# Cross-attention loop: projections set directly behind the scores and inside the products, the bound's sum inside the third product

### What is the reference?

```python
q = (Q @ Wq.T + bq).reshape(B, Sq, N_HEADS, HEAD_DIM).transpose(0, 2, 1, 3)
k = (K @ Wk.T + bk).reshape(B, Sk, N_HEADS, HEAD_DIM).transpose(0, 2, 1, 3)
v = (V @ Wv.T + bv).reshape(B, Sk, N_HEADS, HEAD_DIM).transpose(0, 2, 1, 3)
scores = jnp.einsum('bhqd,bhkd->bhqk', q, k) / jnp.sqrt(jnp.asarray(HEAD_DIM, q.dtype))
scores = scores + mask
attn = jax.nn.softmax(scores, axis=-1)
out = jnp.einsum('bhqk,bhkd->bhqd', attn, v)
out = out.transpose(0, 2, 1, 3).reshape(B, Sq, D_MODEL)
return out @ Wo.T + bo
...
x = _layernorm(x + _L0_attn_ref(...), axis=-1)
x = _layernorm(x + _L0_xattn_ref(x, ctx_1024, ctx_1024, ...), axis=-1)
x = _layernorm(x + _L0_ffn_ref(...), axis=-1)
```

### What does the change do?

In batches 1 to 14 the order becomes: scores, k1, product with k2 inside it; scores, v0, product with v1 inside; scores, v2, product with the sum inside; scores (next batch), k0, product. "Inside" is ahead of the last four of the product's 24 matmuls, the narrow ones of the third tile. VectorE takes v2 ahead of the bound, and the next k0 ahead of the evacuation of the output bank. The wait for the sum's readers (`shift_ready`) now stands ahead of k0, and the sum waits until v2 is read. Batch 0 keeps its order.

```diff
-                def product(u, j):
+                def product(u, j, within):
+
                     for i in range(UT):
                         t = UT * j + i
                         for n in range(2 * GROUPS):
+                            if i == UT - 1 and n == GROUPS:
+                                within()
...
                     n = b + 1
-                    return (((n, 1),), ((n, 2),), ((n, 3),), ((n, 4),), (), ((n, 5),), (),
-                            ((n + 1, 0),) if n + 1 < B else ())
+                    return (((n, 1),), ((n, 2),), ((n, 3),), ((n, 4),), ((n, 5),), (),
+                            ((n + 1, 0),) if n + 1 < B else (), ())
...
+                        if b > 0 and there(b + 1) and j == 3:
+                            pe.wait_ge(shift_ready, b + 2)
                         for sequence, n in planned[2 * j]:
                             project(sequence, n)
                         if not there(b + 1):
                             last_of_all(j)
-                        elif j == 2 and b > 0:
-                            pe.wait_ge(bank_read, 6 * b + 5)
-                            pe.wait_ge(terms_ready, b + 2)
-                            sum_terms()
...
-                        product(u, j)
+                        later = planned[2 * j + 1]
+
+                        def within():
+                            if b > 0 and there(b + 1) and j == 2:
+                                pe.wait_ge(bank_read, 6 * b + 6)
+                                pe.wait_ge(terms_ready, b + 2)
+                                sum_terms()
+                            for sequence, n in later if b > 0 else ():
+                                project(sequence, n)
+
+                        product(u, j, within)
...
-                        if there(b + 1) and j == 2:
-                            pe.wait_ge(shift_ready, b + 2)
-                        for sequence, n in planned[2 * j + 1]:
-                            project(sequence, n)
+                        if b == 0:
+                            if j == 2:
+                                pe.wait_ge(shift_ready, 2)
+                            for sequence, n in later:
+                                project(sequence, n)
...
-                        take_bound(b + 1, 1 - u)
-                    take_v(b, 1 - u, 2)
-                    evacuate(b, u)
-                    if there(b + 2):
-                        take_k(b + 1, u, 0)
+                    take_v(b, 1 - u, 2)
+                    if isinstance(b, int) and b == 0:
+                        evacuate(b, u)
+                        take_k(b + 1, u, 0)
+                    else:
+                        take_bound(b + 1, 1 - u)
+                        if there(b + 2):
+                            take_k(b + 1, u, 0)
+                        evacuate(b, u)
```

### What does the profiler show before the change?

One profiled execution on the slowest core, in us unless ns is written; L12 is line 12 of the kernel. 1 busy time (PEld: TensorE's weight loads), 2 busy tenths in 40 slices (PEclk: granted clock), 3 DMA queues, 4 the chain that ended last, 5 costly groups with the idle time before them and its releaser, 6 DMA issues.

```text
span 420.9 us, 17770 instructions
## 1 busy us (share of the span) xinstructions
PE 402.6 (96%) x8049; PEld 314.3 (75%) x8049; DVE 198.9 (47%) x496; ACT 257.2 (61%) x310; POOL 49.0 (12%) x62
## 2 busy tenths in 40 slices
PE   9988899999999999999999999999999999999992
PEld 5765577677677686686686686686879899999991
DVE  4587655445446446446446446444684421111114
ACT  5447656776776776776766766766685426444450
POOL 4401000000000000000000000404020024222003
PEclk9999999999999999999999999999999999999997
DMA  7600211220210210210211211013000031111001
GB/s 228 194 5 2 75 40 40 76 73 7 78 60 20 76 57 23 78 42 37 76 39 40 78 36 43 3 37 121 2 2 1 2 104 47 52 50 51 2 0 51
DMA packets 7102, 21.53 MB, mean 51 GB/s; under 512 B 1145, under 2 KB 3458, under 8 KB 7026
## 3 DMA queue, kind: packets, MB, share of 16 engines
q1 hardware_dynamic: 7026, 20.37, 14.9%
HBM read 19.91 MB, written 0.46 MB: 48 GB/s over the span
## 4 chain that ended last, share of the span: by engine, by line
PE 82%; issue 7%; DVE 5%; ACT 2%; POOL 1%; DMA 1%; POOLq 0%; ACTq 0%; DVEq 0%
PE ps L1199 20%; PE ps L1215 18%; PE ps L1053 10%; PE ps L1044 10%; PE ps L1990 8%; PE ps L1966 6%; PE ps L916 2%; ACT probs L1390 2%; PE ps L715 1%; PE ps L679 1%; DMA contexts_or_experts<-in_experts 1%; PE ps L724 1%; PE ps L659 1%; PE ps L706 1%; PE ps L1229 1%
## 5 line engine op out<-in xcount | busy, mean ns | idle before, releaser
L1390 ACT ACTIVATE probs<-ps,shift 125x896 f32<-125x896 f32 x192 | 179.5, 1006 | 79.4 <-PE ps L1199 79.4
L1199 PE MATMUL ps<-q_own,k_t 32*125 32x224 f32 x1536 | 93.1, 369 | 1.6 <-ACT probs L1390 1.6
L1199 PEld LDWEIGHTS ps<-q_own,k_t 32*125 32x125 f32 x1536 | 65.0, 181 | 38.5 <-ACT probs L1390 28.1
L1215 PEld LDWEIGHTS ps<-probs,values 125*32 125x32 f32 x3072 | 75.2, 110 | 19.0 <-issue 13.4
L1215 PE MATMUL ps<-probs,values 125*32 125x168 f32 (+1 forms) x3072 | 85.9, 260 | 0.2 <-ACT probs L1390 0.2
L2057 ACT ACTIVATE hid<-ps,b 128x512 f32<-128x512 f32 (+1 forms) x72 | 42.8, 637 | 46.5 <-PE ps L1966 46.5
L1990 PE MATMUL ps<-contexts_or_experts,hid 128*128 128x128 f32 x504 | 59.1, 275 | 1.0 <-DVE acc L2164 0.6
L1990 PEld LDWEIGHTS ps<-contexts_or_experts,hid 128*128 128x128 f32 x504 | 58.4, 192 | 1.9 <-ACT hid L2057 1.5
L1063 DVE COPY values<-ps 125x512 f32<-125x512 f32 x47 | 32.5, 692 | 45.9 <-PE ps L1053 45.1
L1053 PE MATMUL ps<-wts,contexts_or_experts 128*32 128x128 f32 (+1 forms) x1536 | 51.2, 274 | 0.5 <-DVE shift L1428 0.5
L1044 PE MATMUL ps<-contexts_or_experts,wts 128*32 128x500 f32 x384 | 49.1, 587 | 1.4 <-DVE q_t L1444 0.7
(11 more groups left out here) (161 smaller groups left out, 237.0 us busy)
## 6 DMA issues: line engine op xcount, KB each, us to landing
contexts_or_experts<-in_ctx_t SPq DMA_DIRECT2D x16, 750.0 KB, 4.3
contexts_or_experts<-in_experts SPq DMA_DIRECT2D x9, 512.0 KB, 3.5
x_and_y_cross<-in_mask SPq DMA_DIRECT2D x1, 656.2 KB, 10.7
const<-in_constants SPq DMA_DIRECT2D x1, 580.0 KB, 11.5
xt<-in_x_t SPq DMA_DIRECT2D x2, 224.0 KB, 2.8
xn<-in_x SPq DMA_DIRECT2D x1, 448.0 KB, 5.9
wts<-in_w_t SPq DMA_DIRECT2D x1, 384.0 KB, 4.8
out<-x_and_y_cross SPq DMA_DIRECT2D x1, 256.0 KB, 2.5
```

The source lines that it names most:

```text
L1199: last = nc.tensor.matmul(ps[0:KW, bank, at:at + GW], k_t[u][rows_, t * KW:(t + 1) * KW], q_own[u][rows_, :, :].rearrange("p h s -> p (h s ...
L1215: last = nc.tensor.matmul(ps[32 * g:32 * g + 32, OUT_BANK, at:at + w], values[u][0:KW, t, VC * h:VC * h + 32], probs[j % 2][0:KW, bank, fi ...
L1390: nc.scalar.activation(probs[j % 2][0:KW, 2 * pair:2 * pair + 2, :], ps[0:KW, 2 * pair:2 * pair + 2, 0:2 * GW], ACT.Exp, bias=shift[u][0:K ...
```

### How fast was the old version?

| | |
|---|---|
| time, median of 3 runs | 422.95 us |
| the profiled execution: time | 422.49 us |
| the profiled execution: span | 420.9 us |
| TensorE matmuls busy | 402.6 us, 96% |
| ScalarE busy | 257.2 us, 61% |
| VectorE busy | 198.9 us, 47% |
| scores on TensorE, L1199 (x1536) | 93.1 us busy |
| product on TensorE, L1215 (x3072) | 85.9 us busy |
| value projection, L1053 (x1536) | 51.2 us busy |
| key projection, L1044 (x384) | 49.1 us busy |
| exponentials on ScalarE, L1390 (x192) | 179.5 us busy, 79.4 us idle before them, behind the scores |

### What happened to the run time?

The kernel needs nearly the same time, 0.29% more.

The changed kernel took 424.42 us (median; 423.73 to 424.81), the kernel before, beside it, 423.18 us: ratio 1.0029, 95% interval 1.0018 to 1.0039. That is 1.24 us slower.

The account below looks back on a forecast made before the run. TensorE was taken to set the pace, with ScalarE second bound in the short units. 14 batches times 2 waits of 0.05 us is 1.4 us; 422.95 + 1.4 = 424.3 us, 8 in 10 between 421.3 and 426.0.

Parts of the forecast that it names:

- the projections had only just time enough before: Long units: second projection needs the shared bank; its weights loaded 0.11 us behind VectorE's reading, a lead now used up.
- The size of the waits: Second projection of each long unit: TensorE waits some 0.05 us, up to 0.1; 1.4 us over 14 batches.
- both short units stretched by the wait for ScalarE: Units with one projection: scores stretch from 1.34 to 1.46 us waiting for ScalarE, whose round is 3.59 us.
- the short units would gain nothing: Short units: moving projections and sum may save at most 0.1 us a batch, where ScalarE's 3.59 us already holds.
- The case for a faster kernel: Stretched scores fall from 1.46 to 1.34 us, 1.7 us less, 421.3 us; faster by over 0.2%: 0.22.

### Why was the prediction right?

**The outcome and its main cause.** The kernel became 1.24 us slower (424.42 against 423.18 us, ratio 1.0029, interval 1.0018 to 1.0039); 424.3 us was forecast, by a growth of 1.4 us. The cause is the one PSUM bank that all projections share: put four narrow matmuls earlier, the second projection of a long unit (one with two projections: k1 and k2, or v0 and v1) is ready to start before VectorE's reading of the first has set the bank free. With VectorE reading only half of each projection, and the changed order kept, the time was that of the kernel before (422.84 us against 422.76, ratio 1.0000, 0.9988 to 1.0012) and a batch fell from 15.97 to 15.87 us; the same halved reading in the kernel before gave nothing (1.0003).

**That the projections had only just time enough before: right.** The forecast read that k2's weights came 0.11 us behind the end of the reading, and took that as used up. After the change they come 0.11 us behind it again, now with 0.20 us of waiting marked ahead of them. With the reading halved they came 0.18 us behind its end (193.98 to 194.16 us) and no wait was marked. So 0.11 us is, but for rounding (0.10 in a few places), the shortest hand-over that these traces show. Before the change the start of the weights only happened to fall on it: with the same halved reading in the kernel before, the bank was free 0.26 us sooner and the batch did not get shorter. The forecast read this for the keys alone; the values had 0.16 us, so 0.05 to spare.

**The size of the waits: right in sum, not in its parts.** Forecast were 0.05 us in each of two long units, picked between nothing and the 0.1 us by which the projection moved. Averaged over twelve batches of the trace, ScalarE's starts show 0.07 us with the keys, 0.02 with the values, and 0.01 in the short unit (one with a single projection) that holds the sum, which had been given no wait; 0.10 us in all against 0.10. That the sum fits so closely is partly luck: too much for the values made up for too little for the keys. The keys lose more than the values, which fits that reading their third takes 0.74 us and reading the values' 0.69. These parts are read from one trace of each kernel; only their sum was timed. The forecast had both short units stretched by the wait for ScalarE, scores of 1.46 us instead of 1.34. In the unit with the sum they took 1.36, so TensorE had only 0.02 us to spare there; the sum now waits for the bank, marked 0.15 us, that reserve is gone (1.34), and the unit takes 3.60 instead of 3.59 us on average.

**That the short units would gain nothing: right.** The forecast was that up to 0.1 us of TensorE's time might be saved there, and that ScalarE's round (2.81 us of exponentials and 0.78 until the next) would hide it. Both units took 3.59 us on average before, and the one with k0 does after. With only the two long units put back the batch took 15.87 us, no less than the 15.86 of the kernel before. The case for a faster kernel, scores falling from 1.46 to 1.34 us, did not come: the scores behind k0 took 1.46 us before and the scores behind the product take 1.45 us after, and in either order the trace marks 0.18 us of waiting for ScalarE inside them.

**Why k2 waits for the whole reading, and what the split costs.** The Trainium skill, "PSUM — Partial Sum Buffer", section "PSUM bank collisions raise a hardware error", says to guard PSUM with semaphores by bank and quadrant, not by address. This kernel's `bank_read` does so behind each whole reading, and the trace agrees: with a wait marked, the next weights start 0.10 to 0.11 us behind the end of the reading. No run here let the two meet. Going from the product to a projection and back inside the product costs nothing that can be read (1.05 + 0.10 us split, 1.15 whole), and both use tiles of 32 columns. The Trainium skill, "TensorEngine Tiling (Array Packing)", section "Key Properties", says that changing the tiling mode drains TensorE. The trace is in line with it: the first piece behind the scores, which use tiles of 32 rows, takes longer (v0 1.01 us behind them, v1 0.88 inside or behind a product). That the switch is the reason was not tested.

### What carries over to other kernels?

Before moving a producer ahead on a busy engine, find what hands it its buffer, and measure the lead in the old trace: if the first use already starts at the shortest hand-over, moving it forward turns into waiting. Moved four matmuls earlier, the work cost 0.11 us a batch here, and eight earlier 0.97 us (16.83 - 15.86). Where another engine's round sets the pace of a stage, as ScalarE's 3.59 us in the short units, the new order of the busy engine's pieces did not shorten it.

### What did the runs show of the hardware that was not expected?

Splitting a product by a projection with the same column tiles was free: with the bank ready in time the pieces were 1.05, 0.84 and 0.10 us, against 1.15 and 0.84 us with k2 behind the product.

The wait marked at the weights does not measure what it costs. With the projections four matmuls earlier, 0.20 us ahead of k2's weights made the unit 0.07 us longer than in the kernel before, and 0.15 ahead of v1's made it 0.02 (averages over twelve batches). There the mark is too large. With the bank ready, k2's weights began at 194.16 us and its piece of the chain at 194.49, 0.33 us later; in the changed kernel these are 194.61 and 194.75, 0.14 us. So part of the wait only uses up the lead that the weights have over their piece. With the projections eight matmuls earlier the mark is too small: 0.30 us ahead of k2's weights and 0.25 ahead of v1's, while the units are 0.36 and 0.31 us longer than in the kernel before (4.67 against 4.31, 4.69 against 4.38).

```profile
201.86 0.16 PEld L1044 LDWEIGHTS ps<-contexts_or_experts,wts 128*32 128x32 f32 x8 [0.30 <-DVEq L1497]
```

The hand-over itself, when TensorE stands still for it, is 0.10 us in the chain (0.11 by the timeline, which has the reading 0.01 us shorter): with the projections eight matmuls earlier 0.03 us, 0.03 at VectorE's semaphore instruction and 0.04, between the end of the reading at 201.76 and the next projection at 201.86 us.
